# A one-core graph layer: one square sum less per tile, the second bias added by VectorE, and the aggregation closed by its last edge

**Profiler page.** How to read it: one execution, slowest core, us unless ns; L and a number is a source line. 1 busy time by engine, 2 the same in 40 slices (tenths; PEclk the granted TensorE clock), 3 DMA queues, 4 the chain that set the end, 5 groups by cost and what they waited for, 6 DMA issues and landing times.

```text
span 3036.4 us, 41900 instructions
## 1 busy us (share of the span) xinstructions
PE 2507.6 (83%) x11618; PEld 2009.8 (66%) x11618; DVE 1815.2 (60%) x6217; ACT 1351.5 (45%) x3456; POOL 1879.5 (62%) x1958
## 2 busy tenths in 40 slices
PE   5678888888888888888888888888888883899997
PEld 4566666667666666666666666666666662788886
DVE  6746767667676676676766767667676675411111
ACT  4544544545445454454454544545445440022222
POOL 0027777777777777777777777777777771022221
PEclk9889999989999999999999999999999995599999
DMA  6424444444444444444444444444444441011111
GB/s 207 145 82 123 123 139 127 129 133 123 138 132 124 137 124 134 132 124 138 124 131 133 123 139 127 130 135 120 139 133 123 137 122 59 14 52 52 52 52 36
DMA packets 192822, 352.64 MB, mean 116 GB/s; under 512 B 52836, under 2 KB 118010, under 8 KB 192516
## 3 DMA queue, kind: packets, MB, share of 16 engines
q0 software_dynamic: 91568, 253.11, 28.9%
q1 hardware_dynamic: 95974, 92.52, 9.3%
q10 hardware_dynamic: 5072, 4.57, 0.5%
HBM read 292.30 MB, written 57.75 MB: 115 GB/s over the span
## 4 chain that ended last, share of the span: by engine, by line
PE 41%; DVE 18%; DMA 14%; ACT 10%; POOL 8%; issue 7%; ACTq 1%; DVEq 0%; POOLq 0%
PE bank L1091 16%; DMA msg<-xn_dram,window 11%; POOL msg L759 7%; PE bank L1121 7%; PE qkv L1580 5%; PE bank L1155 3%; DMA resident<-pair_dram,resident 3%; DVE sel L918 2%; PE bank L1174 2%; PE bank L1378 1%; PE qkv L1131 1%; PE bank L1141 1%; DVE work L939 1%; DVE work L933 1%; DVE work L932 1%
## 5 line engine op out<-in xcount | busy, mean ns | idle before, releaser
L759 POOL DMA_INDIRECT msg<-xn_dram,window x1764 | 1769.9, 1003 | 643.7 <-issue 365.7
L1091 PE MATMUL bank<-msg,sel 128*128 128x256 f32 x3528 | 1047.7, 420 | 221.4 <-DMA msg<-xn_dram,window 175.0
L1091 PEld LDWEIGHTS bank<-msg,sel 128*128 128x128 f32 x3528 | 660.1, 205 | 456.3 <-issue 204.7
L918 DVE TENSOR_SCALAR sel<-iota,window_dst,window 128x128 f32<-128x128 f32 x1764 | 524.4, 357 | 8.0 <-PE bank L1213 0.6
L847 ACT ACTIVATE work<-bank,cols 128x256 f32<-128x256 f32 x294 | 147.3, 557 | 565.8 <-PE bank L1121 565.8
L1121 PE MATMUL bank<-resident,wqkvT 128*128 128x256 f32 x1176 | 295.9, 397 | 1.1 <-ACT work L847 1.1
L1431 POOL DMA_INDIRECT resident<-pair_dram,resident x50 | 48.4, 968 | 355.4 <-DVE resident L1504 338.0
L1121 PEld LDWEIGHTS bank<-resident,wqkvT 128*128 128x128 f32 x1176 | 237.5, 202 | 38.5 <-ACT work L847 1.5
L977 DVE SCALAR_TENSOR_TENSOR work<-work,cols,bank 128x256 f32<-128x256 f32 x98 | 47.0, 480 | 302.2 <-PE bank L1107 300.1
L1131 PE MATMUL qkv<-mixW,work 128*128 128x128 f32 x1176 | 202.6, 276 | 0.0
L334 DVE TENSOR_TENSOR work<-work 128x2 f32<-128x2 f32 (+2 forms) x309 | 49.5, 160 | 255.6 <-ACT work L784 121.4
(11 more groups left out here) (260 smaller groups left out, 3754.3 us busy)
## 6 DMA issues: line engine op xcount, KB each, us to landing
msg<-xn_dram,window POOLq DMA_INDIRECT x1764, 2.8
pair_dram<-work SPq DMA_DIRECT2D x98, 256.0 KB, 2.5
xn_dram<-work SPq DMA_DIRECT2D x14, 896.0 KB, 7.6
work<-xn_dram SPq DMA_DIRECT2D x98, 128.0 KB, 3.6
work<-in_x SPq DMA_DIRECT2D x97, 128.0 KB, 3.6
out<-work SPq DMA_DIRECT2D x97, 128.0 KB, 3.3
work<-in_x SPq DMA_DIRECT2D x13, 896.0 KB, 5.9
window<-in_edges SPq DMA_DIRECT2D x98, 27.0 KB, 2.3
```

What stands on the lines that cost most here:

```text
L759: nc.gpsimd.indirect_dma_start(out=msg[q][:, :], out_offset=None, in_=xn_dram[:, :], in_offset=bass.IndirectOffsetOnAxis(ap=window[t % WIN ...
L918: v.tensor_scalar(sel[k % RING][:, :], iota[:, :], window_dst[b][:, k % SLOTS:k % SLOTS + 1], window[b][:, k % SLOTS, 2:3].bitcast(F32), A ...
L1091: te.matmul(agg[h][:, 0:D], sel[q][:, :], msg[q][:, :], start=(k % SLOTS == 0), stop=False, skip_group_check=True).then_inc(slot_used, 1)
```

**Timings so far.**

| what | value |
| --- | --- |
| time, median of 3 runs | 3033.52 us (3033.31 to 3033.52) |
| the profiled execution's own time, and its span | 3038.04 us, 3036.4 us |
| busy in the span: TensorE, VectorE, ScalarE, GpSimd | 83%, 60%, 45%, 62% |
| TensorE, VectorE, ScalarE, GpSimd busy in 1000 to 1047 us (one step) | 39.89, 31.23, 23.56, 36.03 us |
| granted TensorE clock in that step, share of full speed | 0.96 |
| GpSimd gathers `msg` (L759), all | 1764 of 1.003 us on average |
| closing product (L1107) in 250 to 2480 us, TensorE busy | 190 instructions, 26.9 us |
| second sum of the nested pair (L778, 128x1536) in 250 to 2480 us | 95 of 1.442 us |

**Reference program.**

```python
xn = _layernorm(x)
# graph branch
msgs = edge_weight[:, None] * xn[src]
agg = segment_sum(msgs, dst, num_segments=N)
h = relu(((1.0 + eps) * xn + agg) @ W1.T + b1)
gnn = h @ W2.T + b2
# mix branch, c = 1; proj clips a row's norm at 1 - 1e-5
h = logmap0(proj(xn)); h = batchnorm(conv1d(h, w_qkv)); qkv = proj(expmap0(relu(h)))
t = logmap0(proj(qkv))                      # 768 channels
s = conv1d(conv1d(t, w_dw), w_pw)           # 768 channels made from t
ai = proj(expmap0(concatenate([t, s])))     # norm over the 1536 channels of t and s
... # q, k, v from logmap0(proj(ai)); linear attention; w_res; expmap0
x = x + gnn + mix
x = x + ffn(_layernorm(x))                  # the top half of the rows by a gate
```

**Patch.**

`mix_norms` computed two sums of squares per tile: over `t` alone and over `t` and `s` together; the smaller of two factors made from them was taken. Now only the one over both is computed, and the columns of the factors are one wide. The bias `b2` was added to the second layer's product by a product of a row of ones with `b2_row`; now VectorE adds `b2_row` to the input rows, ahead of adding the product from PSUM. The product with zeros that closed `agg`, and its semaphore `agg_done`, are gone: the remainder loop now stands in TensorE's program ahead of the tile's 18th edge, that edge's product closes the sum, and VectorE waits on `slot_used`.

```diff
--- before.py
+++ after.py
@@ -613,16 +613,15 @@
         pair = [view(work, 7936, 2, D), view(work, 10176, 2, D)]
 
         sq_ts = view(work, 8448, QC * P).bitcast(BF16)
-        sq_t = view(work, 10688, QC * P // 2).bitcast(BF16).rearrange("p (k c) -> p k c", c=P)
         sq_om = view(work, 8448, D).bitcast(BF16)
         sq_ft = [view(work, 8832 + P * h, P).bitcast(BF16) for h in range(2)]
         mix_s = [view(work, 9216 + 64 * h, 64) for h in range(2)]
-        nsq = [m[:, 0:2] for m in mix_s]
+        nsq = [m[:, 0:1] for m in mix_s]
         n3sq = [m[:, 2:3] for m in mix_s]
         s_col = [m[:, 4:5] for m in mix_s]
         c_col = [m[:, 5:6] for m in mix_s]
-        s_y = [m[:, 6:8] for m in mix_s]
-        s_t = [m[:, 8:10] for m in mix_s]
+        s_y = [m[:, 6:7] for m in mix_s]
+        s_t = [m[:, 8:9] for m in mix_s]
         n3_y = [m[:, 10:11] for m in mix_s]
         n3_t = [m[:, 11:12] for m in mix_s]
         pair_s = view(work, 9344, 64)
@@ -635,7 +634,7 @@
 
         slot_used = sem("slot_used")
         msg_landed = [sem(f"msg_landed{q}") for q in range(RING)]
-        sel_ready, agg_done = sem("sel_ready"), sem("agg_done")
+        sel_ready = sem("sel_ready")
         window_landed = [sem(f"window_landed{b}") for b in range(WINDOWS)]
         dst_ready = sem("dst_ready")
         rem_used, rem_edges_landed, rem_dst_ready, rem_ready, rem_landed = (
@@ -773,10 +772,8 @@
 
             def mix_norms(i, h):
                 act.wait_ge(s2_done, i * 2 + (h + 1))
-                s.activation(sq_t, qkv[:, :, :, 0, :].rearrange("p r i c -> p (r i) c"),
-                             ACT.Square, accum_out=nsq[h][:, 0:1])
                 s.activation(sq_ts, qkv.rearrange("p r i s c -> p (r i s c)"),
-                             ACT.Square, accum_out=nsq[h][:, 1:2]).then_inc(nsq_ready, 1)
+                             ACT.Square, accum_out=nsq[h]).then_inc(nsq_ready, 1)
 
             def mix_s_seed(i, h, link):
                 act.wait_ge(nsq_ready, i * 2 + (h + 1))
@@ -897,7 +894,7 @@
             tail_var_seed(NS - 1, tail)
             tail.close()
 
-        MIX_LINKS, TAIL_LINKS = 26, 18
+        MIX_LINKS, TAIL_LINKS = 24, 20
 
         def main_vector(dve, stats_turn):
             v = nc.vector
@@ -923,8 +920,7 @@
 
                 dve.wait_ge(s_seed, i * 2 + (h + 1))
                 newton(v, link, s_y[h], nsq[h], s_t[h])
-                link(v.tensor_scalar(s_y[h], s_y[h], AMAX, 1.0, ALU.mult, ALU.min))
-                v.tensor_tensor(s_col[h], s_y[h][:, 0:1], s_y[h][:, 1:2], ALU.min).then_inc(s_ready, 1)
+                v.tensor_scalar(s_col[h], s_y[h], AMAX, 1.0, ALU.mult, ALU.min).then_inc(s_ready, 1)
 
             def mix_recip(i, h, link):
 
@@ -971,7 +967,7 @@
                 link(v.scalar_tensor_tensor(f4, e4, BALL, n4_y, ALU.min, ALU.mult))
 
             def take_sup(i, h):
-                dve.wait_ge(agg_done, i * 2 + (h + 1))
+                dve.wait_ge(slot_used, RING + (2 * i + h + 1) * SLOTS)
                 dve.wait_ge(xnin_landed[h], i * 16 + 16)
                 after(dve, sup_turned, i * 2 + (h - 1))
                 v.scalar_tensor_tensor(sup[h], xnin[h], eps1_col, agg[h][:, 0:D], ALU.mult, ALU.add
@@ -980,6 +976,7 @@
             def combine(j, h, link):
                 dve.wait_ge(w2_done, j * 2 + (h + 1))
                 dve.wait_ge(xin_landed[h], j * 16 + 16)
+                link(v.tensor_tensor(xin[h], xin[h], b2_row[:, :], ALU.add))
                 v.tensor_tensor(u_row, xin[h], banks[W2_BANK[h]][:, 0:D], ALU.add).then_inc(w2_read, 1)
                 dve.wait_ge(w2_read, j * 2 + (h + 1))
                 link(v.scalar_tensor_tensor(x2b[h], ft[h], f_col[h], u_row, ALU.mult, ALU.add))
@@ -1082,16 +1079,7 @@
             rem = pe.alloc_register("rem_t")
             pe.reg_mov(rem, 1)
 
-            def edge(i, k):
-                h, q = k // SLOTS, k % RING
-                if k % SLOTS == 0:
-                    after(pe, sup_ready, i * 2 + (h - 1))
-                pe.wait_ge(sel_ready, i * STEP_SLOTS + (k + 1))
-                pe.wait_ge(msg_landed[q], i * (16 * TURNS) + 16 * (k // RING + 1))
-                te.matmul(agg[h][:, 0:D], sel[q][:, :], msg[q][:, :], start=(k % SLOTS == 0), stop=False,
-                          skip_group_check=True).then_inc(slot_used, 1)
-
-            def end_tile(i, h):
+            def remainder(i, h):
                 def body():
                     r = pe.snap(rem, min_val=1, max_val=1 << 20)
                     pe.wait_ge(rem_ready, r)
@@ -1104,8 +1092,18 @@
                 with pe.If(more > 0):
                     with pe.Fori(0, more):
                         body()
-                te.matmul(agg[h][:, 0:1], zeros[:, :], zeros[:, 0:1], start=False, stop=True,
-                          skip_group_check=True).then_inc(agg_done, 1)
+
+            def edge(i, k):
+                h, q = k // SLOTS, k % RING
+                first, last = k % SLOTS == 0, k % SLOTS == SLOTS - 1
+                if first:
+                    after(pe, sup_ready, i * 2 + (h - 1))
+                if last:
+                    remainder(i, h)
+                pe.wait_ge(sel_ready, i * STEP_SLOTS + (k + 1))
+                pe.wait_ge(msg_landed[q], i * (16 * TURNS) + 16 * (k // RING + 1))
+                te.matmul(agg[h][:, 0:D], sel[q][:, :], msg[q][:, :], start=first, stop=last,
+                          skip_group_check=True).then_inc(slot_used, 1)
 
             def mix_h1(i, q):
 
@@ -1178,16 +1176,13 @@
             def tail_w2(j, h):
                 pe.wait_ge(g1_ready, j + 1)
                 for c in range(C):
-                    te.matmul(banks[W2_BANK[h]][:, 0:D], gT[:, c, h * P:(h + 1) * P], w2T[:, c],
-                              start=(c == 0), stop=False)
-                ins = te.matmul(banks[W2_BANK[h]][:, 0:D], ones[0:1, :], b2_row[0:1, :], start=False, stop=True)
+                    ins = te.matmul(banks[W2_BANK[h]][:, 0:D], gT[:, c, h * P:(h + 1) * P], w2T[:, c],
+                                    start=(c == 0), stop=(c == C - 1))
                 ins.then_inc(w2_done, 1)
 
             def step(i, j):
                 for k in range(STEP_SLOTS):
                     edge(i, k)
-                    if k % SLOTS == SLOTS - 1:
-                        end_tile(i, k // SLOTS)
                     if j is not None:
                         for h in range(2):
                             if k == PE_AT["supT"][h]:
```

**Estimate beforehand.** GpSimd's back-to-back gathers were taken to bound the 49 steps. From 3033.5 us, 1.5 us saved in the drain and 3 us of added contention gave 3035 us, range 3028 to 3048 us.

**After the run.** New time over old: 1.0043, so close to no change.

The changed kernel took 3046.36 us (median of 8 runs, 3042.29 to 3049.52), the kernel before 3033.52 us beside it (8 runs, 3028.63 to 3036.57). The ratio is 1.0043, 95% interval [1.0032, 1.0054]: slower by 0.43%. The time lies in the forecast range of 3028 to 3048 us, near its upper end; the forecast of "within 0.2%" did not come true. One further execution of the kernel after, not among the 8, took 3033.89 us, so single executions of it spread over more than 15 us.

A forecast was written before the change was run, and what follows sets the result against it.

The forecast's parts named there:

- what paces the stretch: In the 49 steps, 250 to 2480 us: GpSimd's 1706 gathers run back to back, 2231 us, never waiting for TensorE.
- gain of 1 to 2 us in the drain after the last gather: After the last gather: square sum and bias products go, two added sums of 0.42 us come, net -1 to -2 us.
- contention with VectorE: In the gathers of the steps: VectorE's work presumably lengthens them from 0.95 to 1.003 us on average, 90 us in all.
- the term of +3 us for added contention: In the steps' gathers: 98 added sums lengthen them, 1.5 us if spread evenly, perhaps 8 us if wide SBUF sums dominate.
- strongest way to slower: At the gathers: each of 98 added sums holds one for half its length or more, 20 us, about 3053 us; slower 0.22.
- a way to faster: In the steps: shorter chains move VectorE's work off the gathers, a few us; chance 0.12 for faster by over 0.2%.
- the remainder ahead of the last edge: On TensorE at a tile's end: a read and a branch are reordered, absorbed by its ring of 18 places; no size given.

**Why the prediction was right in range and too small in the change.**

**The main cause.** The change is 0.43% slower (12.8 us) because it adds wide two-input sums on VectorE and moves the other wide two-input operations, so that gathers are held longer. Such an operation has both inputs in SBUF and is 256 or 512 elements wide. A gather that GpSimd issues while one is under way ends 0.82 us after that operation's end instead of 0.947 us after its own start, and this lengthening is in the time microsecond by microsecond: GpSimd's 1764 gathers stand in one row with 0.30 us between them, and that row took 2207.6 to 2207.8 us plus the lengthening in each of eleven profiles of the two kernels and six variants of them. Mean lengthening was 108.1 us after and 97.6 us before, 10.6 us more; less some 2 us that were saved outside the row, the profiled executions come out 8.2 us apart. About half of the 10.6 us are gathers held by the added bias sums themselves (5.1 us on average), the rest is older work that fell on other gather starts. With the two-input operations replaced by one-input ones in both kernels, which took 80 and 85 us of lengthening out, the times were 2955.5 and 2958.4 us, 2.9 us apart.

**Right: what paces the stretch.** It was said that GpSimd's gathers run without waiting from 250 to 2480 us, so that work taken off TensorE and ScalarE isn't in the time. TensorE lost 91 us of busy time and ScalarE 79 us, and the longest wait before a gather stayed 0.3 us. With the square sum alone left out, 80.6 us less of ScalarE work gave a ratio of 0.9992 [0.9983, 1.0001]. The forecast gain of 1 to 2 us in the drain after the last gather was seen as well: from the last gather's end to the last gate value it took 21.7 and 22.6 us in the two profiles of before and 19.1 to 20.0 in the three of after; of this, 1.2 us were left at the kernel's end.

**Right: that contention with VectorE is the way in which the change reaches the path.** It was taken from single gathers of 1.34 us beside the usual 0.95, and put at 90 us in all; it is 96 to 99.

**Wrong: its size for the change.** The step that failed is the term of +3 us for added contention, made from 1.5 us (lengthening spread evenly over VectorE's busy time) and 8 us (carried by wide sums). It measured 10.6 us. The forecast was slower by 1.5 us, so the direction was right and the size was not; the range held the result because it reached 13 us above the forecast, not because a term of the sum gives it; that much was luck. Two things were wrong in the term. First, the lengthening is not spread over VectorE's time: it comes from the operations with both inputs in SBUF, and only from their part behind a gather's start (all else comes to 5 to 8 us). Second, it was scaled with the added work, 98 sums of 0.42 us. For the added sums themselves that scaling does: the 543 us of wide two-input operations in the 49 steps of before held gathers for 92 us, so 41 us more make 7 us, an estimate, and the added sums hold 19 to 32 gathers for 3.6 to 6.1 us in the three profiled executions of after. The forecast's strongest way to slower, every added sum holding a gather for half its length, had the price of one right (0.19 us where 0.21 was said) and the count wrong, 19 to 32 of 98. What the sum left out, and the prediction named only as a way to faster, is old work moved: the operation that finishes `v_raw` holds 59 to 74 gathers for 23.2 to 29.1 us (45 to 50 for 17.7 to 19.7 before), the one that starts the last `om` 23.9 to 29.7 us (12.2 to 13.9), while the last `om` operation, 4.7 to 9.3 us before, holds nearly none (0.2 to 0.5).

**Not foreseeable by adding.** With the bias sum alone on VectorE the kernel took 3024.0 us, ratio 0.9959; the square sum alone gave 0.9992, the closing product and the remainder alone 0.9982; all three together 1.0043. A sum of parts gives the wrong sign. With gathers every 1.25 us, VectorE's mix chain starts later against its step's first gather, in the median over the steps, by 0.2 to 0.7 us in the first and third and by 1.1 to 1.7 us in the second execution of the kernel after, with 5 to 15 us more lengthening, and by 1.6 to 2.2 us with the bias alone, with 9 to 13 us less. The first and third have the same shifts and differ by 5.1 us of lengthening, so such a median doesn't fix it either: 5 ns of offset can decide over 0.52 us of holding. That the place decides is shown; which lengthening a given shift brings was not worked out ahead by anything here, and the expectation for the bias alone missed by 16 us and more.

**The rivals.** That the remainder ahead of the last edge delays TensorE fell: that part alone was 0.18% faster. That the added sum's own holding is the whole cost fell too: it is at most 6.1 of 10.6 us. The variant meant to free only that sum (a constant product in its place) took 3038.6 us, but its operation still held 24 gathers (1.4 us) and ran 0.288 us instead of 0.418, so it moved the schedule as well and decides nothing on its own. A lower TensorE clock as such doesn't pace the row of gathers, which never waited for TensorE and kept its 2207.7 us at granted clocks from 0.91 to 0.95; whether the clock shifts VectorE's work against the gathers, and so makes part of the spread, was not tested.

**What stays open.** Between the 12.8 us of the timed medians and the 8.2 us of the profiled executions 4.6 us are left. The profiled executions are few, those of the kernel after differ by 6 us in lengthening, and the median of the kernel before itself was 3033.5, 3037.1 and 3034.5 us beside the three sets of runs. Why one execution has more holding than another isn't shown.

**What to carry to other kernels.**

Where GpSimd issues gathers back to back and sets the pace, count as its cost not only its own operations but every wide VectorE operation on two SBUF tiles that a gather can start in; here they cost 91 to 92 us in a kernel of 3035 us, more than any of the three edits could take off TensorE or ScalarE. Small edits elsewhere then act through the schedule: test each part and the whole, expect parts not to add, and take a difference of 0.4% as a matter of phase until more than one profile says otherwise. The way to a lasting gain is to take operations out of that collision, not to shift it: those with an input in PSUM held no gather here. One-input forms from SBUF to SBUF still held the gathers that started inside them, but were shorter; here, with the second inputs left out of the result, they took the kernel to 2955 us.

**What the runs showed of the hardware that was not expected.**

- The holding goes both ways, and the border is sharp. Over the eight profiles with all wide two-input operations in place, 2496 of 2496 gathers that start more than 0.045 us behind such an operation's start, with 0.15 us or more of it left, are held for its whole remainder, up to 0.52 us. Of the 220 that start within its first 0.045 us, 206 are not held, and then the operation takes 0.03 to 0.08 us longer. Operations that begin after the gather's start cost it nothing; those that begin within 0.02 us of it take up to 0.03 us longer themselves.
- A gather that is held always needs another 0.82 us from the operation's end, against 0.947 us unheld.
- `tensor_scalar` by an immediate ran a 128x256 operation in 0.288 us, where the two-input sum took 0.418 us, and held gathers like it (24 of 24). With a column as scalar one such operation (L1003 of the kernel before without two-input operations) took 0.35 us where it held a gather (12 times) and 0.42 us where it didn't though a gather started inside it, 0.09 to 0.10 us behind its start (3 times): there too the one that isn't held up holds up the other.
- The same kernel, the one after, had 104.3, 110.7 and 109.4 us of lengthening in three executions: its spread in time (3042 to 3050 us) is of that size.
